# Node features kept by columns in a two-layer graph kernel: residual, bias term and output of shape features x nodes

**Profile.** How to read it: one execution, slowest core, us unless ns; L and a number is a source line. 1 busy time by engine, 2 the same in 40 slices (tenths; PEclk the granted TensorE clock), 3 DMA queues, 4 the chain that set the end, 5 groups by cost and what they waited for, 6 DMA issues and landing times.

```text
span 687.0 us, 9978 instructions
## 1 busy us (share of the span) xinstructions
PE 680.7 (99%) x3094; PEld 560.9 (82%) x3094; DVE 556.9 (81%) x1079; ACT 390.8 (57%) x536; POOL 13.8 (2%) x35
## 2 busy tenths in 40 slices
PE   8999999999999999999999999999999999999997
PEld 5788888888888888888888888888888888888885
DVE  6986679569866966886697679679988999999996
ACT  5887433641653364245427433753886767777774
POOL 0100000000000000000000000000001000000000
PEclk9999999999999999999999999999999999999999
DMA  8995443453345245434524543595689989999961
GB/s 331 397 368 180 164 150 116 165 179 115 122 154 182 92 153 161 144 120 155 183 95 149 171 146 111 176 295 170 218 318 413 336 308 326 412 409 410 409 265 31
DMA packets 47546, 151.15 MB, mean 220 GB/s; under 512 B 5104, under 2 KB 9360, under 8 KB 47520
## 3 DMA queue, kind: packets, MB, share of 16 engines
q1 hardware_dynamic: 46144, 146.56, 59.9%
q0 software_dynamic: 1376, 4.29, 1.7%
HBM read 144.54 MB, written 6.29 MB: 220 GB/s over the span
## 4 chain that ended last, share of the span: by engine, by line
PE 98%; DMA 1%; DVE 0%; ACT 0%; issue 0%; SPq 0%; ACTq 0%; DVEq 0%
PE bank L949 29%; PE bank L951 29%; PE bank L950 29%; PE bank L1005 2%; PE bank L1044 2%; PE bank L994 2%; PE bank L992 2%; PE bank L991 2%; PE bank L1019 1%; DMA adj_raw<-adj_t 1%; PE bank L1012 1%; PE bank L1106 0%; DVE node_b_new L934 0%; DVE normed L939 0%; ACT act_f L441 0%; ACT act_hi L443 0%
## 5 line engine op out<-in xcount | busy, mean ns | idle before, releaser
L651 DVE TENSOR_TENSOR adj_lo<-adj_raw,adj_hi 128x1024 fp32r<-128x1024 f32 x220 | 264.6, 1221 | 42.1 <-ACT adj_hi L427 39.2
L427 ACT ACTIVATE adj_hi<-adj_raw 128x1024 fp32r<-128x1024 f32 x188 | 198.0, 1063 | 156.2 <-PE bank L951 154.0
L949 PE MATMUL bank<-adj_hi,h_hi 128*128 128x512 f32 x504 | 199.3, 396 | 0.1
L951 PE MATMUL bank<-adj_hi,h_lo 128*128 128x512 f32 x504 | 196.3, 390 | 0.0
L950 PE MATMUL bank<-adj_lo,h_hi 128*128 128x512 f32 x504 | 196.2, 389 | 0.0
L951 PEld LDWEIGHTS bank<-adj_hi,h_lo 128*128 128x128 f32 x504 | 94.6, 188 | 20.0
L949 PEld LDWEIGHTS bank<-adj_hi,h_hi 128*128 128x128 f32 x504 | 94.7, 188 | 19.6 <-ACT act_hi L443 0.5
L950 PEld LDWEIGHTS bank<-adj_lo,h_hi 128*128 128x128 f32 x504 | 94.7, 188 | 18.5
L949 PE MATMUL bank<-adj_hi,x_hi 128*128 128x512 f32 x248 | 97.0, 391 | 0.0
L951 PE MATMUL bank<-adj_hi,x_lo 128*128 128x512 f32 x248 | 96.5, 389 | 0.0
L950 PE MATMUL bank<-adj_lo,x_hi 128*128 128x512 f32 x248 | 96.5, 389 | 0.0
(11 more groups left out here) (114 smaller groups left out, 572.5 us busy)
## 6 DMA issues: line engine op xcount, KB each, us to landing
adj_raw<-adj_t SPq DMA_DIRECT2D x224, 512.0 KB, 4.4
more_raw<-adj_t SPq DMA_DIRECT2D x32, 512.0 KB, 9.2
x_kept<-x_new POOLq DMA_DIRECT2D x8, 256.0 KB, 2.8
node_b_kept<-node_b_new POOLq DMA_DIRECT2D x8, 256.0 KB, 3.2
x<-x_kept SPq DMA_DIRECT2D x8, 256.0 KB, 4.0
node_b<-node_b_kept SPq DMA_DIRECT2D x8, 256.0 KB, 5.2
staged<-x SPq DMA_DIRECT2D x7, 256.0 KB, 10.1
y<-x SPq DMA_DIRECT2D x3, 512.0 KB, 11.3
```

What stands on the lines that cost most here:

```text
L427: nc.scalar.activation(adj_hi[:, c % RING, :], adj_raw[:, c % RAW_RING, :], ACT.Copy).then_inc(hi_ready, 1)
L651: nc.vector.tensor_tensor(adj_lo[:, c % RING, :], adj_raw[:, c % RAW_RING, :] if raw is None else raw, adj_hi[:, c % RING, :].bitcast(F32) ...
L949: nc.tensor.matmul(acc, hi, right_hi, start=start, stop=False)
L951: return nc.tensor.matmul(acc, lo, right_hi, start=False, stop=stop)
```

**Starting point.**

| what | value |
|---|---|
| median of 3 runs | 688.74 us (688.57 to 688.88) |
| profiled execution, its own time | 688.68 us |
| its span, first to last instruction | 687.0 us |
| granted TensorE clock, mean | 0.998 of full speed |
| TensorE matmul busy | 680.7 us (99%) |
| VectorE busy | 556.9 us (81%) |
| ScalarE busy | 390.8 us (57%) |
| DMA, mean over the span | 220 GB/s; 265 to 413 GB/s in the last 12 of 40 slices |
| chain that ended last | TensorE 98%, DMA 1% |

**Computes.**

```python
h   = relu(layernorm(x))
# layer 0: the same adj for both branches, three 128x128 layers each
for v, eps, W, b in ((h, eps1, W1, b1), (x2, eps2, W2, b2)):
    t = (2 + eps) * (adj @ v)
    for i in range(3): t = relu(t @ W[i].T + b[i])
x0  = x + concat(t1, t2) @ Wm.T + bm
# layer 1
h2   = relu(layernorm(x0))
node = h2 @ W1k                        # N x 16
y    = einsum('nk,nkf->nf', node, einsum('nc,kcf->nkf', h2, W2k))
out  = x0 + relu(adj @ y + node @ b)
```

**Patch.**

`x0`, `node_b` and the output are kept as features x nodes. The merge becomes the same three-product form as the mlp layers (`Wm` split once, the third layer's activations split as well); bias `bm` is a per-partition scalar; `x` comes in a second time, transposed by the host, for the residual. A new step `rows_of_x0` transposes `x0` so that VectorE takes moments and normalizes from PSUM. `aux` splits into `node` (16 columns, float32) and `node_b` (three products). In the second pass the transposes back are gone, VectorE reads the accumulator directly, and the last block starts its accumulation with `node_b + x0` (split, times the identity), so that a single `max` with `x0` ends it: `max(a + nb + x0, x0) = x0 + relu(a + nb)`. The finishing steps of other blocks move to other chunks. The host transposes the output.

```diff
-FIRST_PASS = {"mlp": (1, 2, 3), "merge": 5, "residual": 5, "root": 6, "scale": 7, "normalize": 7, "turn": 8, "aux": 9, "pair": lambda n: 10 + n // 3}
-SECOND_PASS = {"mlp": (3, 5, 7), "merge": 8, "residual": 9, "root": 10, "scale": 10, "normalize": 12, "turn": 14, "aux": 16, "pair": lambda n: 17 + n * 2}
+FIRST_PASS = {"mlp": (1, 2, 3), "merge": 5, "residual": 5, "rows": 6, "root": 6, "scale": 6, "normalize": 6, "turn": 8, "aux": 9, "pair": lambda n: 10 + n // 3}
+SECOND_PASS = {"mlp": (3, 5, 7), "merge": 9, "residual": 9, "rows": 11, "root": 12, "scale": 12, "normalize": 14, "turn": 16, "aux": 18, "pair": lambda n: 19 + n * 2}
...
             def merge(b):
+                pe.wait_ge(bank_weighed, b * BANKS + 1)
                 for br in range(BRANCHES):
-                    pe.wait_ge(act_f32_ready[br], (b + 1) * (LAYERS + 1))
-                pe.wait_ge(bank_weighed, b * BANKS + 1)
+                    w = slice(br * D, (br + 1) * D)
+                    pe.wait_ge(act_hi_ready[br], (b + 1) * (LAYERS + 1))
+                    nc.tensor.matmul(merged[:], wm_hi[:, w], act_hi[:, br, :], start=(br == 0), stop=False)
+                    nc.tensor.matmul(merged[:], wm_lo[:, w], act_hi[:, br, :], start=False, stop=False)
+                    pe.wait_ge(act_lo_ready[br], (b + 1) * (LAYERS + 1))
+                    done = nc.tensor.matmul(merged[:], wm_hi[:, w], act_lo[:, br, :], start=False,
+                                            stop=(br == BRANCHES - 1))
+                done.then_inc(merge_done, 1)
+
+            def rows_of_x0(b):
+                pe.wait_ge(x0_ready, b + 1)
                 for j in range(TILES):
                     cols = slice(j * P, (j + 1) * P)
-                    for br in range(BRANCHES):
-                        done = nc.tensor.matmul(merged[:, cols], act_f32[:, br, cols], wm[:, br * D:(br + 1) * D],
-                                                start=(br == 0), stop=(br == BRANCHES - 1))
-                done.then_inc(merge_done, 1)
+                    done = nc.tensor.transpose(x0_rows[:, cols], x0_new[:, cols], ident[:])
+                done.then_inc(rows_done, 1)
...
             def aux(b):
                 pe.wait_ge(h2t_f32_ready, b + 1)
                 for j in range(TILES):
-                    at = (j % 2) * AUX
-                    done = nc.tensor.matmul(mlp_acc[j // 2][:, at:at + AUX], h2t_f32[:, j * P:(j + 1) * P], aux_w[:],
-                                            start=True, stop=True)
-                    if j % 2 == 1:
-                        done.then_inc(aux_done, 1)
+                    done = nc.tensor.matmul(node_acc[:, j * K:(j + 1) * K], h2t_f32[:, j * P:(j + 1) * P],
+                                            small[:, 0:K], start=True, stop=True)
+                done.then_inc(node_done, 1)
+                pe.wait_ge(h2t_lo_ready, b + 1)
+                exact(node_b_acc[:], w1b_hi[:], w1b_lo[:], h2t_hi[:], h2t_lo[:], start=True,
+                      stop=True).then_inc(node_b_done, 1)
...
-                if c == 0 and before is not None:
-                    pe.wait_ge(act_hi_ready[0], before * LAYERS + 1)
+                if c == 0 and before is not None:
+                    pe.wait_ge(act_f32_ready[0], before * (LAYERS + 1) + 1)
...
-            def finish(b, parity):
+            def finish(b, parity, acc, used):
+                ve.wait_ge(chunk_used, used)
...
-                nc.vector.tensor_tensor(biased_y[:], out_acc[parity][:].rearrange("p (t d) -> p t d", t=TILES),
-                                        node_b[:, t, :], ALU.add).then_inc(biased, 1)
+                nc.vector.tensor_tensor(biased_y[:], acc[:], node_b[:, cols_of(b)], ALU.add).then_inc(accy_out, 1)
...
             def finish_half(b, parity, half):
+                ve.wait_ge(chunk_used, 2 * BLOCKS * CHUNKS)
                 ve.wait_ge(out_stored[parity], (b - parity) * 8 + 16)
-                nc.vector.scalar_tensor_tensor(out_buf[parity][:, own, :], biased_y[:, own, :], 0.0, x0[:, t, :],
-                                               ALU.max, ALU.add).then_inc(out_ready, 1)
+                nc.vector.tensor_tensor(out_buf[parity][:, own], acc_y[parity][:, own], x0[:, cols_of(b)][:, own],
+                                        ALU.max).then_inc(out_ready, 1)
...
-            def turn_back(b, parity):
-                pe.wait_ge(accy_out, b + 1)
...
-                for j in range(TILES):
-                    cols = slice(j * P, (j + 1) * P)
-                    done = nc.tensor.transpose(out_acc[parity][:, cols], act_f32[:, parity, cols], ident[:])
-                done.then_inc(back_done, 1)
...
+            for b in range(OPEN, BLOCKS):
+                pe.wait_ge(accy_out, b - OPEN + 1 if b < OPEN + 2 else b - 1)
+                if b == BLOCKS - 1:
+                    pe.wait_ge(ident_r_ready, 1)
+                    pe.wait_ge(joined_lo_ready, 1)
+                    nc.tensor.matmul(acc_y[1][:], ident_r[:], h2t_hi[:], start=True, stop=False)
+                    nc.tensor.matmul(acc_y[1][:], ident_r[:], h2t_lo[:], start=False, stop=False)
                 for c in range(CHUNKS):
-                    second_pass_chunk(acc_y[parity], c, c, (b + BLOCKS) * CHUNKS + c)
-                    if c == 1:
-                        turn_back(b - 1, 1 - parity)
+                    second_pass_chunk(acc_y[b % 2], c, c, (b + BLOCKS) * CHUNKS + c, opened=(b == BLOCKS - 1))
```

More of the change, by code:

```diff
@@ L36, in plan, with two_layer_graph_kernel @@
     return by_chunk
-def two_layer_graph_kernel(nc, first, x, adj_t, x2, square_w, merge_w, small_w, basis_w, row_w, pair_w, out):
+def two_layer_graph_kernel(nc, first, x, x_t, adj_t, x2, square_w, merge_w, small_w, basis_w, row_w, pair_w, out):
     N = x.shape[1] * P
@@ L93, in tiles_of, with cols_of @@
         return slice(g * TILES, (g + 1) * TILES)
+    def cols_of(g):
+        return slice(g * BLOCK, (g + 1) * BLOCK)
     def x2_loads(g):
@@ L113, in two_layer_graph_kernel @@
         y = sb("y", [P, NODE_TILES, D])
-        aux_w = sb("aux_w", [P, AUX])
-        small = sb("small", [P, K + BRANCHES * LAYERS])
+        w1b_hi = sb("w1b_hi", [P, D], F32R)
+        w1b_lo = sb("w1b_lo", [P, D], F32R)
+        small = sb("small", [P, K + BRANCHES * LAYERS + 1])
         basis = sb("basis", [K, D + P])
-        rows = sb("rows", [P, D + BRANCHES])
+        eps = sb("eps", [P, BRANCHES])
         ident = sb("ident", [P, P])
+        ident_r = sb("ident_r", [P, P], F32R)
         ln_eps = sb("ln_eps", [P, 1])
         pool_spare = sb("pool_spare", [P, 1])
+        sb("gap", [P, 16])
         act_f32 = sb("act_f32", [P, BRANCHES, BLOCK])
-        x0_new = sb("x0_new", [P, TILES, D])
-        normed = sb("normed", [P, TILES, D])
-        node_b_new = sb("node_b_new", [P, TILES, D])
+        x0_new = sb("x0_new", [P, BLOCK])
+        normed = sb("normed", [P, BLOCK])
+        node_b_new = sb("node_b_new", [P, BLOCK])
         h2t_hi = sb("h2t_hi", [P, BLOCK], F32R)
@@ L154, in two_layer_graph_kernel @@
         out_buf = [x0_new, normed]
-        normed_x = [normed, x0_new]
+        normed_x = [buf[:].rearrange("p (t d) -> p t d", t=TILES) for buf in (normed, x0_new)]
         def long_ring(c):
@@ L216, in two_layer_graph_kernel @@
         square_lo_ready = sem("square_lo_ready")
-        aux_w_ready = sem("aux_w_ready")
+        w1b_hi_ready = sem("w1b_hi_ready")
+        w1b_lo_ready = sem("w1b_lo_ready")
+        wm_hi_ready = sem("wm_hi_ready")
+        wm_lo_ready = sem("wm_lo_ready")
+        first_xt_in = sem("first_xt_in")
+        xt_in = sem("xt_in")
         pair_hi_ready = sem("pair_hi_ready")
@@ L244, in two_layer_graph_kernel @@
         accy_out = sem("accy_out")
-        back_done = sem("back_done")
-        biased = sem("biased")
+        joined = sem("joined")
+        joined_hi_ready = sem("joined_hi_ready")
+        joined_lo_ready = sem("joined_lo_ready")
+        ident_r_ready = sem("ident_r_ready")
         out_ready = sem("out_ready")
@@ L276, in load_x2, with load_xt @@
                              x2[:, tiles_of(g), :]).then_inc(x2_in[slot], 16)
+            def load_xt(n):
+                if n == 0:
+                    sp.wait_ge(normed_ready, BLOCKS)
+                if n < BLOCKS - 1:
+                    sp.dma_start(y[:, tiles_of(n + 1), :], x_t[:, tiles_of(n + 1), :]).then_inc(xt_in, 16)
             def load_pair(n):
@@ L318, in _ @@
                     load_pair(c // 2)
+                if c >= RAW_RING:
+                    load_xt(c - RAW_RING)
                 slot_free(1, c)
@@ L352, in store @@
                 sp.wait_ge(out_ready, b + 2)
-                sp.dma_start(out_tiles[b], out_buf[parity][:]).then_inc(out_stored[parity], 16)
+                sp.dma_start(out[:, cols_of(b)], out_buf[parity][:]).then_inc(out_stored[parity], 16)
             def store_half(b, parity, half):
-                t = slice(half * TILES // 2, (half + 1) * TILES // 2)
```

(136 more changed lines are left out.)

136 lines of the change are left out of this document (59 added, 77 removed).

**Estimate beforehand.** TensorE was taken to bound the kernel, with 98% of the chain. Body about -0.2 us, tail about -1.9 and early wait -0.5 summed to -2.6 us, giving 686.2 us, within 684.4 to 689.2 us.

**Effect.** Run time went up by 0.56%.

The changed kernel takes 692.88 us (median, 692.64 to 693.14) against 688.88 us before in the same comparison: a ratio of 1.0056, 95% interval 1.0045 to 1.0067. It is slower by 0.6%, 4.0 us. The profiled execution after has a span of 691.1 us against 687.0 us, so its trace carries the whole difference.

What follows compares the result with a forecast made beforehand.

Steps and rivals of the forecast that it cites:

- the price of the narrow matmuls: In each block's node step: eight float32 passes of at most 0.11 us each, estimated at 0.6 us together.
- TensorE bounds the kernel: Whole kernel: TensorE holds 98% of the chain without gaps between matmuls, so its gains and losses are counted, plus the tail.
- Merge, 1.78 to 1.36 us: Merge of each block: six three-product matmuls, 1.36 us in place of 1.78, saving 0.42 us per block, 3.4 us in eight.
- Transposes of x0, +0.44 us: New transposes in each block: cost what the turn costs, 0.44 us, adding 3.5 us.
- The aux step: Each block: 0.98 us becomes three products (0.68) and four narrow float32 matmuls (0.6), growing 0.3 us, 2.4 us in eight.
- Seven sets of transposes back gone, -3.1 us, identity products +0.45 us: Second pass: removing seven sets of transposes back saves 3.1 us; two identity products cost 0.45 us.
- The tail, -1.9 us: End of kernel: two operations of about 0.42 us directly follow the accumulator, replacing copy, transposes and operations; saves about 1.9 us.
- The early wait, -0.5 us: At the first block change: the wait, released by one ScalarE operation less, may give 0.5 us.
- The new chain of moments, scaling and normalizing: VectorE, from the x0 transposes to the turn: takes about 4.1 us, fitting within two TensorE chunks, 5.4 us.
- The route named for a slower end: VectorE's chain exceeds 5.4 us or finishing in blocks 4 and 5 starves split chunks: 0.7 us a block, about 692 us.
- The three sets of transposes back in block 4: Second pass, block 4: counted among the seven removed sets saving 3.1 us together, with no new wait booked.

**Why the prediction was wrong.**

The main cause of the slower kernel is the work per block that the change adds to TensorE, the engine that holds 98% of the chain before. A first-pass block takes 62.47 us where it took 61.75, +5.0 us over seven blocks (+4.9 net of 0.1 us of an early wait that went), and no wait stands in it: leaving out three of the four new transposes took 0.34 us off each block (690.12 us), leaving out three of the four 16-column matmuls took 0.71 us off (686.74 us, faster than before). The second cause is a stretch in block 4 that hangs on the DMA and makes it 2.6 us longer; with only the order of the loads changed the kernel took 690.53 us. With that order the change is still slower than before, by 0.24% (0.14 to 0.33%). Two terms of the prediction failed, by 2.6 us each: the price of the narrow matmuls, and the transposes back in block 4, whose removal was booked as a gain with no wait behind it.

The prediction was 686.2 us, a sum of -2.6 us; the span moved by +4.1 us. Point by point:

- **TensorE bounds the kernel, so its gains and losses are counted.** Right. It is why each term below shows up in the time.
- **Merge, 1.78 to 1.36 us.** Right: 1.36 us measured, -0.42 us a block, 3.4 us in eight.
- **Transposes of x0, +0.44 us.** Right: 0.44 us measured, 3.5 us in eight blocks.
- **The aux step, said to grow by 0.3 us a block from an estimate of 0.6 us for eight narrow passes.** This is the term of the sum that was mis-sized. It grew by 0.62 us (0.98 to 1.60), 5.0 us in eight blocks where 2.4 were booked. The prediction had the right bound, 0.11 us a pass, and then took less because the matmuls have only 16 columns. Eight passes take 0.80 us, and the next product 0.34 us instead of 0.23; together this makes 0.11 us a pass, the bound itself. With three of the four narrow matmuls left out the block got 0.71 us shorter, 0.11 to 0.12 us for each of the six passes. Why part of the price stands on the next product was not tried. The Trainium skill, page "TensorE: Matmul & The Clock Gate", section "LDWEIGHTS (loading the stationary operand)", gives the time of a weight load as the number of its columns over 1.2, in ns: for 128 columns 107 ns. By that rule the eight loads take an estimated 0.85 us whatever the moving operand's width; the distance of the passes in the trace agrees, with 0.80 us and 0.11 us more on the product behind. The loads' own rows overlap (0.19 us each, 1.08 us for the eight together) and don't decide it. The rows show that the price does not fall with the columns; that the load of the weights makes it was not tried by itself.
- **The rest of the first pass.** Merge, transposes and aux make +0.64 us a block, the period rose by 0.72. The rest stands in the products behind these steps, which take up to 0.235 us from start to start before they are back at 0.227. With them counted to their step the new transposes cost 0.50 us, aux grows by 0.64, the turn by 0.03, and the merge saves 0.44: together 0.73. Nothing in the sum stood for this, and why those products are longer was not tried.
- **Seven sets of transposes back gone, -3.1 us, identity products +0.45 us.** Right where it can be seen alone: blocks 5 and 7 are 0.48 and 0.44 us shorter, and block 6 is level because the two identity products stand behind it. The three sets of block 4 are the exception, below.
- **The tail, -1.9 us.** Right: -1.93 us.
- **The early wait, -0.5 us.** Right in kind, a little less. Before, two matmuls at the change to block 1 took 0.47 and 0.34 us from start to start; after, both take 0.227. That is 0.35 us, and 0.39 with the products behind.
- **The new chain of moments, scaling and normalizing needs 4.1 of 5.4 us and fits.** Right: 4.2 us, with two chunks, 5.5 us, to cover it. The route named for a slower end, this chain or VectorE's finishing steps starving the ring, is not the one that came. Its 0.7 us a block and about 692 us nearly match the measured 0.72 us and 692.88 us, but by luck: the 0.72 us is TensorE's own work and no wait, and the total has a stall on the DMA in it.
- **The three sets of transposes back in block 4 booked as a gain, with no new wait.** This step failed: a wait was put at nothing, without a reason. The trace of before had the sign, ScalarE waiting 2.0 us for chunks at the end of the opening and in block 4, while 409 GB/s were moved in that block. (The page before shows 31 to 413 GB/s in its last 12 slices, not 265 to 413.) Twelve loads of 512 KB go out for block 4 in the 11.55 us before it starts, four of them for its last chunks, with those of block 5 behind. Before, the block took 23.19 us with three sets of transposes back (1.3 us) in it, and TensorE did not wait; after, it could have taken 21.8 us and took 24.33. Of the 1.3 us saved there nothing was kept and 1.1 us more was lost. With the four loads issued behind those that are needed first, it takes 21.76 us, at 410 GB/s in place of 411. So transfers not yet needed slowed those that were. That the transposes had given the transfers just the time they wanted is a reading: 1.3 us at 409 GB/s are an estimated 0.5 MB, one chunk. Putting them back was not tried. The Trainium skill, page "DMA: Bandwidth & Descriptors", section "Issuing engines are not separate DMA queues", says that DMAs issued by different engines run on the same 16 DMA engines and interleave; here all came from one queue, and the run shows that their order still decides.
- **The opening.** 106.05 to 107.14 us: the node work of block 7 (+0.7) and one set of transposes gone (-0.44) give +0.3, a gap of 0.61 us at 517.95 us and one of 0.12 us the rest. The first stands where ScalarE and VectorE catch up on the third mlp layer's rounding and split, which are new, and on the moments; that these are its cause is read from their place in the timeline and was not tried. The second is ScalarE's wait for `y`: it went when the last piece of `y` was rounded one step later, in a kernel that took 692.32 us, no different from the changed one.

Booked -2.6 and measured +4.1 are 6.7 us apart: 2.6 from the narrow matmuls, 0.6 from the slightly longer products behind the float32 steps, 2.6 from block 4, 0.7 from the two gaps in the opening, and 0.1 from the early wait; 0.1 is left over.

**What to carry to other kernels.**

When one engine holds nearly the whole chain, a new layout is worth what it takes off that engine over all blocks: here transposes were taken out of the second pass's body and its tail (28 and 4) and as many put in by the first, while node and `node_b`, which had shared one float32 matmul, cost more once split (1.60 us for 0.98). A bound read from a row (0.11 us a pass) is kept until a row shows less for the narrower shape; here narrow moving operands did not make a pass cheaper. Work taken away from TensorE in block 4, where ScalarE already waited for the DMA, gave nothing back until the transfers were put in the order of need; such a wait on an engine off the chain is worth a term in the sum.

**What the runs showed of the hardware.**

- A float32 matmul with 16 moving columns cost 0.22 to 0.24 us of TensorE (three fewer took 0.67 us off the chain and 0.71 us off the block), as much as one with 128 columns (0.22 us in the merge before, 1.78 us for eight). With one such matmul left the chain showed 0.13 us for it and 0.33 in place of 0.23 us for the next product, so the narrow instructions' own rows show too little.
- Float32r products of 128x128 by 128x512 start 0.227 us apart at a granted clock of 1.0; behind float32 matmuls or transposes the first took 0.31 to 0.33 us and the ones after it up to 0.235 us, in all 0.10 to 0.14 us more behind each step of 128-column or wider passes.
- In a block that moved 410 to 411 GB/s, the place of four transfers of 512 KB in one queue's order decided over 2.6 us of TensorE's time in the traces and 2.4 us between the medians, with the same bytes moved.
- While block 4 hung on the DMA, its length varied from 23.15 to 24.33 us over three programs that are the same there, one trace each; the first-pass periods of the three programs with the same first pass agreed within 0.02 us.
